# A two-layer graph network on one core: TensorE picks six columns of a turn in the first stage, and the picked group moves in the layer stages

## The edit

In the first stage the last six columns of a turn (26 to 31) are picked and 26 gathered; they cross from the seventh group into the eighth and fill a second PSUM bank. In the layer stages four columns are still picked, now those of the seventh group (24 to 27), and the eighth is gathered. In the first stage VectorE makes its matrices after columns 0 to 18 of a turn, before the change after 4 to 22. The spread of the next turn's numbers stays behind the store of the seventh group. Tiles for the numbers and matrices grow from 512 to 768 columns.

```diff
-PICK = RING - 1
+TURN = RING * G
+PICK = RING - 2
+WIDE = 8
+FIRST_PICK = (26, PICK * G, PICK * G)
+PICKED = (TURN - 26, G, G)
+SPREAD_MAX = PICKED[0] * P
-AFTER_V = {4 + t: t for t in range(len(PICK_V))}
+AFTER_V = [{shift + t: t for t in range(len(PICK_V))} for shift in (0, G, G)]
...
-        pulled_to = ps_c.rearrange("p (j f) -> p j f", j=G)
+        pulled_to = [b.rearrange("p (j f) -> p j f", j=G) for b in (ps_c, ps_o[0])]
...
+        def is_picked(q, c):
+            return FIRST_PICK[q] <= c < FIRST_PICK[q] + PICKED[q]
...
 # SyncE, in the turn
-                        if s == PICK - 1:
+                        if s == RING - 2:
                             sp.wait_ge(matched_a, ...)
-                            sp.dma_start(spread[:], turns_of[bass.ds(i + 1, 1)]...
+                            sp.dma_start(spread[:, 0:PICKED[q] * P], turns_of[bass.ds(i + 1, 1)]...
...
 # GpSimd
-                    if n % RING == PICK:
+                    mine = [j for j in range(G) if not is_picked(q, n % RING * G + j)]
+                    if not mine:
                         continue
-                    for j in range(G):
+                    for j in mine:
...
 # ScalarE and VectorE make matrices of PICKED[q] * P columns
+                w = PICKED[q] * P
...
 # TensorE
-                        for j in range(G):
+                        for j in range(PICKED[q]):
                             for c in range(3):
-                                last = nc.tensor.matmul(pulled_to[:, j], ...
+                                last = nc.tensor.matmul(pulled_to[j // G][:, j % G], ...
...
 # VectorE, first stage
+                                p = s * G + j - FIRST_PICK[0]
+                                if p == 0 and j:
+                                    dve.wait_ge(pulled, i + 1)
                                 dve.wait_ge(scanned, done)
...
-                                    in1=pulled_to[:, j] if s == PICK else rows[:, s, j],
+                                    in1=pulled_to[p // G][:, p % G] if p >= 0 else rows[:, s, j],
...
-                            if s * G + j in AFTER_V:
-                                match(q, i, AFTER_V[s * G + j])
+                            if s * G + j in AFTER_V[q]:
+                                match(q, i, AFTER_V[q][s * G + j])
```

More of the change, by code:

```diff
@@ L67 @@
 ROOTED = NQ - 2
-PICK = RING - 1
+TURN = RING * G
[4 more added lines that the diff above has]
+SPREAD_MAX = PICKED[0] * P
+HALVES = 3 * 4 * D // SPREAD_MAX
 MIDDLE = NB * P // 2
@@ L116, in graph_layers @@
         table = [nc.dram_tensor(f"table{q}", (NB * P, D), F32).ap() for q in range(PHASES)]
-        picks = nc.dram_tensor("picks", ((TURNS + 1) * G, P), F16).ap()
+        picks = nc.dram_tensor("picks", ((TURNS + 1) * WIDE, P), F16).ap()
         states = [nc.dram_tensor(f"states{q}", (P * K + 1, D if q == 0 else 4 * D), F32).ap()
@@ L200, in graph_layers @@
         second = sb("second", [P, 5 * BATCH * D * 2])
-        spread = sb("spread", [P, G * P], F16)
-        match_v = sb("match_v", [P, SLOTS_V, G * P], BF16)
-        match_a = sb("match_a", [P, SLOTS_A, G * P], BF16)
+        spread = sb("spread", [P, SPREAD_MAX], F16)
+        match_v = sb("match_v", [P, SLOTS_V, SPREAD_MAX], BF16)
+        match_a = sb("match_a", [P, SLOTS_A, SPREAD_MAX], BF16)
         nothing = sb("nothing", [P, P], BF16)
@@ L220, in graph_layers @@
         turned_h = acc
+        apart = turned[:].rearrange("p r f -> p (r f)")[:, 0:HALVES * SPREAD_MAX].rearrange(
+            "p (h f) -> p h f", h=HALVES)
         part = znorm
@@ L252, in graph_layers @@
         ps_c, ps_s = banks[6], banks[7]
-        pulled_to = ps_c.rearrange("p (j f) -> p j f", j=G)
-        spread_p = ps_s[:, 0:G * P // 2].bitcast(F16)
+        pulled_to = [b.rearrange("p (j f) -> p j f", j=G) for b in (ps_c, ps_o[0])]
+        spread_p = ps_s.bitcast(F16)
         lift = [ps[:, s * 3 * 512:(s + 1) * 3 * 512].rearrange("p (a j f) -> p a j f", a=3, j=G)
@@ L391, in nst_turn, with gathers, gathered_before @@
             return 16 * (q * per_stage + n // RING + 1)
+        def is_picked(q, c):
+            return FIRST_PICK[q] <= c < FIRST_PICK[q] + PICKED[q]
+        def gathers(q, s):
+            return sum(not is_picked(q, s * G + j) for j in range(G))
+        def gathered_before(q, s):
+            return 16 * TURNS * sum(gathers(c, s) for c in range(q))
         def per_step(q):
@@ L468, in _ @@
                     sp.wait_ge(picks_a, 1)
-                    sp.dma_start(picks[0:TURNS * G], scaled[0:TURNS * G, 0].bitcast(F16)[:, 0:P]
+                    sp.dma_start(picks[0:TURNS * WIDE], scaled[0:TURNS * WIDE, 0].bitcast(F16)[:, 0:P]
                                  ).then_inc(picks_st, 16)
-                    sp.dma_start(picks[TURNS * G:], scaled[0:G, 0].bitcast(F16)[:, 0:P]
+                    sp.dma_start(picks[TURNS * WIDE:], scaled[0:WIDE, 0].bitcast(F16)[:, 0:P]
                                  ).then_inc(picks_st, 16)
                     sp.wait_ge(picks_st, 32)
-                    turns_of = picks.rearrange("(i j) p -> i (j p)", j=G)
-                    sp.dma_start(spread[:], turns_of[0:1].to_broadcast([P, G * P])
-                                 ).then_inc(spread_in, 16)
+                turns_of = picks.rearrange("(i j) p -> i (j p)", j=WIDE)[
+                    :, (FIRST_PICK[q] % WIDE) * P:(FIRST_PICK[q] % WIDE + PICKED[q]) * P]
+                if q == 1:
+                    sp.wait_ge(spread_in, 16 * (TURNS + 1))
+                if q < 2:
+                    sp.dma_start(spread[:, 0:PICKED[q] * P], turns_of[0:1].to_broadcast(
+                        [P, PICKED[q] * P])).then_inc(spread_in, 16)
                 view = states[q][0:P * K].rearrange("(p k) f -> p k f", k=K)
@@ L485, in _ @@
                                      ).then_inc(stored[g], 16)
-                        if s == PICK - 1:
+                        if s == RING - 2:
                             sp.wait_ge(matched_a, i * len(PICK_A) + (q * TURNS + 1) * len(PICK_A))
-                            sp.dma_start(spread[:], turns_of[bass.ds(i + 1, 1)].to_broadcast(
-                                [P, G * P])).then_inc(spread_in, 16)
+                            sp.dma_start(spread[:, 0:PICKED[q] * P],
+                                         turns_of[bass.ds(i + 1, 1)].to_broadcast(
+                                             [P, PICKED[q] * P])).then_inc(spread_in, 16)
             for b, (n, m) in enumerate(BATCHES):
@@ L608, in _ @@
             act.wait_ge(picks_t, 1)
-            nc.scalar.copy(scaled[0:TURNS * G, 0].bitcast(F16)[:, 0:P], ps_o[0][0:TURNS * G, 0:P]
+            nc.scalar.copy(scaled[0:TURNS * WIDE, 0].bitcast(F16)[:, 0:P], ps_o[0][0:TURNS * WIDE, 0:P]
                            ).then_inc(picks_a, 1)
@@ L632, in spread_turn @@
                 act.wait_ge(matched_v, i * len(PICK_V) + (q * TURNS * len(PICK_V) + 1))
-                act.wait_ge(spread_in, i * 16 + 16 * (q * TURNS + 1))
-                nc.scalar.copy(ps_s[:, 0:G * P // 2], spread[:].bitcast(F32)).then_inc(spread_a, 1)
+                act.wait_ge(spread_in, i * 16 + 16 * (q * TURNS + min(q, 1) + 1))
+                nc.scalar.copy(ps_s[:, 0:PICKED[q] * P // 2],
+                               spread[:, 0:PICKED[q] * P].bitcast(F32)).then_inc(spread_a, 1)
             def match(q, i, u):
@@ L639, in match @@
                 turn = i * len(PICK_A) + q * TURNS * len(PICK_A)
-                act.wait_ge(used_a, turn + (u + SLOTS_A - 1))
-                nc.scalar.activation(turned[:, u % 2], spread[:], ACT.Square,
+                if HALVES == 1 and u == 0:
+                    act.wait_ge(used_a, turn + SLOTS_A)
+                else:
+                    act.wait_ge(used_a, turn + (u + SLOTS_A - 1))
+                if HALVES == 1 and u:
+                    act.wait_ge(matched_a, turn + u)
+                w = PICKED[q] * P
+                nc.scalar.activation(apart[:, u % HALVES, 0:w], spread[:, 0:w], ACT.Square,
                                      bias=node_h[:, b:b + 1]).then_inc(square_a, 1)
                 act.wait_ge(square_a, turn + (u + 1))
-                nc.scalar.activation(match_a[:, u % SLOTS_A], turned[:, u % 2], ACT.Relu,
+                nc.scalar.activation(match_a[:, u % SLOTS_A, 0:w], apart[:, u % HALVES, 0:w], ACT.Relu,
                                      bias=ones[:, 0:1], scale=-1.0).then_inc(matched_a, 1)
@@ L707, in _ @@
                             act.wait_ge(pulled, i + (TURNS * (l + 1) + 1))
-                            source = pulled_to
+                            source = pulled_to[0]
                         else:
-                            act.wait_ge(gathered[g], i * (16 * G) + 16 * G * (TURNS * (l + 1) + 1))
+                            act.wait_ge(gathered[g], i * (16 * G) + (
+                                gathered_before(l + 1, g) + 16 * G))
                             source = rows[:, g]
@@ L834, in _ @@
             pe.wait_ge(picks_v, 1)
```

(34 more changed lines are left out.)

## The computation

```python
# stage 0
msg = norm[:, None] * h[src];  out = h + segment_sum(msg, dst)
x = x + relu(out @ W.T + b);   h = relu(layernorm(x))
# each of two layers
m = concat([h[dst], h[src]]) per tower @ W_pre + b_pre
mean, mean2 = segment_sum(m) / deg, segment_sum(m * m) / deg
mn, mx = segment_min(m), segment_max(m)
comb = concat([h, aggs, aggs * amp, aggs * att])      # aggs: mean, mn, mx, std
x = x + (comb @ W_post + b_post) @ W_lin + b_lin
x = x + gelu(layernorm(x) @ W1 + b1) @ W2 + b2
```

## Baseline

| what | value |
|---|---|
| median of 3 runs | 1868.01 us (1865.19 to 1869.57) |
| the profiled execution's own time, its span | 1871.99 us, 1870.2 us |
| busy: GpSimd, VectorE, TensorE, ScalarE | 61%, 74%, 60%, 49% of the span |
| chain that ended last: GpSimd, "issue" | 42%, 19% |
| gathers of table rows, all stages | 1092, 965 ns each |
| columns of the first stage end on VectorE at | 511.9 us |
| spread to landing, second stage, median | 5.6 us |
| mean granted TensorE clock | 0.797 |

### Profiler output for the unedited kernel

How to read it: one execution, slowest core, us unless ns; L and a number is a source line. 1 busy time by engine, 2 the same in 40 slices (tenths; PEclk the granted TensorE clock), 3 DMA queues, 4 the chain that set the end, 5 groups by cost and what they waited for, 6 DMA issues and landing times.

```text
span 1870.2 us, 43308 instructions
## 1 busy us (share of the span) xinstructions
PE 1114.0 (60%) x13511; PEld 973.0 (52%) x13511; DVE 1376.1 (74%) x3957; ACT 907.5 (49%) x1654; POOL 1136.8 (61%) x1184
## 2 busy tenths in 40 slices
PE   3376556556555456557556558945664655664688
PEld 1365555556423346546546447634654654654576
DVE  7465544554446799999989937869999999997472
ACT  5332122132133566556556537435655656654563
POOL 1777777777650777777777541037777777774400
PEclk8588778788756778878878859977887887887699
DMA  4454444444411587887888741027778778777401
GB/s 125 110 138 115 116 116 118 116 117 115 110 40 50 186 321 293 297 301 294 296 298 297 287 140 45 13 70 255 287 290 310 288 287 312 287 291 270 124 24 36
DMA packets 157479, 354.54 MB, mean 190 GB/s; under 512 B 32380, under 2 KB 105981, under 8 KB 130799
## 3 DMA queue, kind: packets, MB, share of 16 engines
q1 hardware_dynamic: 113695, 265.93, 38.5%
q0 software_dynamic: 40128, 87.57, 18.1%
q10 hardware_dynamic: 3600, 0.40, 0.2%
HBM read 101.26 MB, written 252.53 MB: 189 GB/s over the span
## 4 chain that ended last, share of the span: by engine, by line
POOL 42%; issue 19%; PE 14%; DVE 9%; ACT 7%; DMA 7%; DVEq 1%; ACTq 1%; SPq 0%; POOLq 0%
POOL rows L525 41%; DMA rows<-table,src_i 4%; PE ps L905 3%; PE ps L974 2%; PE ps L963 2%; DVE state L1272 2%; PE ps L1003 2%; PE ps L883 1%; DVE state L1278 1%; PE ps L1013 1%; ACT turned L787 1%; DVE state L1286 1%; DVE match_v L1247 1%; DMA states<-state 1%; PE ps L930 1%
## 5 line engine op out<-in xcount | busy, mean ns | idle before, releaser
L525 POOL DMA_INDIRECT rows<-table,src_i x1092 | 1053.5, 965 | 521.3 <-issue 321.5
L905 PE MATMUL ps<-second,match_v 128*128 128x128 bf16 x8892 | 649.0, 234 | 82.0 <-DVE match_v L1247 80.7
L905 PEld LDWEIGHTS ps<-second,match_v 128*128 128x128 bf16 x8892 | 578.4, 106 | 132.0 <-DVE match_v L1247 117.9
L1272 DVE SCALAR_TENSOR_TENSOR state<-state,lim,ps 128x256 f32<-128x256 f32 x832 | 393.8, 473 | 52.3 <-ACT ps L716 47.3
L1278 DVE SCALAR_TENSOR_TENSOR state<-state,keep,ps 128x256 f32<-128x256 f32 x832 | 394.8, 475 | 0.0
L1247 DVE TENSOR_SCALAR match_v<-ps,node_f 128x512 bf16<-128x512 f16 x741 | 354.5, 478 | 16.4 <-PE ps L905 16.1
L902 PE MATMUL ps<-second,nothing 128*128 128x512 bf16 x39 | 23.7, 608 | 501.9 <-DVE match_v L1247 501.9
L902 PEld LDWEIGHTS ps<-second,nothing 128*128 128x128 bf16 x39 | 4.0, 104 | 515.3 <-DVE match_v L1247 515.3
L1286 DVE SCALAR_TENSOR_TENSOR state<-state,keep,rows 128x128 f32<-128x128 f32 x364 | 126.5, 348 | 183.3 <-DMA rows<-table,src_i 170.3
L641 ACT ACTIVATE turned<-spread,node_h 128x512 f32<-128x512 f16 x234 | 166.9, 713 | 174.6 <-PE ps L905 172.1
L714 ACT ACTIVATE ps<-rows 128x512 f32<-128x512 f32 x182 | 108.0, 594 | 220.1 <-DMA rows<-table,src_i 134.8
(11 more groups left out here) (242 smaller groups left out, 1105.3 us busy)
## 6 DMA issues: line engine op xcount, KB each, us to landing
states<-state SPq DMA_DIRECT2D x208, 1024.0 KB
states<-state SPq DMA_DIRECT2D x104, 256.0 KB
rows<-table,src_i POOLq DMA_INDIRECT x1092
spread<-picks SPq DMA_DIRECT2D x40, 128.0 KB, 5.3
table<-second SPq DMA_DIRECT2D x12, 256.0 KB, 2.3
table<-own SPq DMA_DIRECT2D x5, 320.0 KB, 3.5
out<-cur SPq DMA_DIRECT2D x6, 256.0 KB, 2.3
rows<-states,end_i POOLq DMA_INDIRECT x75, 3.6
```

The source lines that it names most:

```text
L525: pool.indirect_dma_start(rows[:, n % RING, j], None, table[q], bass.IndirectOffsetOnAxis(ap=src_i[:, k:k + 1], axis=0)).then_inc(gathered ...
L905: last = nc.tensor.matmul(pulled_to[:, j], chosen[:, j * P:(j + 1) * P], split[:, b, c], start=False, stop=False)
L1272: nc.vector.scalar_tensor_tensor(out=state[:, g, j, 0:2 * D].rearrange("p (a f) -> p a f", a=2), in0=state[:, pg, pj, 0:2 * D].rearrange(" ...
```

## Forecast, written ahead of the run

The prediction took a closed loop of 34.4 us a turn to bound the first stage, and 28 gathers to stay in the layer stages. 1868 us plus 4.5 (first stage) plus 4.5 (layer stages) gave 1877 us, range 1857 to 1890.

## On the chip

New time over old: 1.0183, so slower.

The changed kernel takes 1901.11 us (median; 1900.2 to 1903.16) against 1867.05 us before: ratio 1.0183, 95% interval [1.0165, 1.0201]. That is 1.8% longer and clear of the noise; whether it reaches 2% the interval leaves open. The profiled execution took 1900.26 us, its span is 1898.2 us.

The account below looks back on a forecast made before the run.

Parts of the forecast that it names:

- Gathers set the pace of the first stage: First stage: 28 gathers take GpSimd 34.7 us a turn, 26 take 32.2 us.
- That gain: First stage: the 32 us that 13 turns with 26 gathers would give back, expected not to arrive.
- The loop: First stage: from one pull through picked columns, spread, landing, copy and match to the next pull, 34.4 us a turn.
- the first stage loses 4.5 us: First stage: last copy starts 5.5 us later, rest of the turn about 1 us shorter, so about 4.5 us lost.
- the slow part of the pull: First stage: the first 33 of a turn's 450 matmuls run at the slow rate after a pause, 94 ns each.
- The fast rate of 57 ns: First stage: the matmuls of a pull behind the first 33 take 57 ns each; whole pull 27.5 us.
- the 5.5 us forecast for the last copy: First stage: with twelve loops the last copy of the spread starts at 485.0 us instead of 479.5.
- the delay shows once at each stage's end: Layer stages: VectorE gets the picked group about 2.2 us later; turns stay near 35 us, 4.5 us lost in all.
- the slack of ScalarE's copy behind the spread's landing: Layer stages: the copy at 835.83 us has about 2.2 us of slack, so the turn stays near 35 us.
- The way to the other side: First stage: TensorE keeps its high clock over the 7 us pause, loop 32.7 us, kernel 1855 us; chance of faster 0.22.

Follow-up runs that it names:

- the layers' half: Against the kernel before, only the layer stages changed (seventh group picked, eighth gathered), the first stage as before: 1890.47 us, ratio 1.0101.

## Review

### Why the prediction had the direction and missed the size

The kernel was forecast at 1877 us, between 1857 and 1890, and took 1901.11 us. The main cause of the measured 34 us is that the change made VectorE and the next turn wait for the end of TensorE's pull (the matmuls that pick the columns of a turn), in two places. In the first stage, which alone costs 15 us (1882.84 us with only that half changed) where 4.5 were forecast, the spread of the next turn's numbers waits for two picked columns; issued one group earlier there, the kernel took 1877.89 instead of 1901.11 us. In the layer stages, which alone cost 22 us (1890.47 us) where again 4.5 were forecast, VectorE stands 2.25 us a turn before the picked group, and has no such time to spare.

**Gathers set the pace of the first stage, and 26 of them would give 32 us back.** The first half held for the kernel before: from 110 to 460 us VectorE waited 147.0 us for gathered rows. The second held for GpSimd alone. With the spread issued earlier its last gather of the stage started 32.2 us sooner than before the change, but VectorE waited for no gather and ended the stage only 14.3 us sooner. The turn of 32.55 us equals 26 gathers at 1.25 us by chance; TensorE's pull (27.9 us) and the pause behind it (4.6 us) give it by themselves.

**That gain doesn't arrive, because pull, picked columns, spread, landing, copy and next pull form a loop.** Right, and shown by that same run: nothing changed but the point of issue, the landing stayed at 3.9 us, and the first stage ended 28.1 us sooner than in the changed kernel.

**The loop is 34.4 us, and the first stage loses 4.5 us.** The turn laid out in the trace is 34.43 us, with a pull of 27.5 us as forecast. The mean of the eleven later turns is 34.85 us. The term that was too small is the slow part of the pull: the first 54 matmuls were put at 4.3 us, from one pull of the trace before; over ten pulls of the changed kernel they took 4.15 to 5.72 us, 4.76 in the mean. The trace before showed that spread already: its first 36 matmuls took 3.25 to 4.05 us in the pulls after 110 us, and the 3.39 us that were read are among the shorter. That the pull of this one turn came out at 27.5 us is in part luck. The fast rate of 57 ns was read from a row of 36 weight loads (PEld, 2.05 us), while matmuls start 56 ns apart, so 417 of them were put at some 0.5 us too much; and some 0.6 us were left for the bias matmuls, which take 0.61 us at the front of the pull and 0.49 us at its end. The second thing missed is the first turn, 39.4 us: the copy was made at 71.57 us, but the first match came only at 75.98, when VectorE had finished splitting the table. In the kernel before, the first two turns were short (32.2 and 25.0 us), since gathers had run ahead; a closed loop can't use such a lead. The first turn's 5.0 us over the forecast loop and eleven times 0.45 us, less the 0.6 us by which the first copy came earlier, are the 9.3 us that lie between the 5.5 us forecast for the last copy and the 14.8 us found; the stage ended 13.8 us later.

**In the layer stages the turn stays near 35 us, and the delay shows once at each stage's end, 4.5 us in all.** This is the step that failed: 15 us between the two traces and 22 us with that half alone. The 2.2 us by which the picked group comes later was right (2.25 us of standing in the trace). What it was held against was wrong: the slack of ScalarE's copy behind the spread's landing. That copy did come to wait, 12 times and 13.4 us in the second stage where before it waited twice and 3.6 us, but this was not what cost the time: with the spread issued earlier in the layers too, the copy waited for no landing and turns were 35.6 us still. The 2.25 us should have been held against VectorE's own time. VectorE's 64 column steps and 19 matches take 32.9 us of a turn (ten turns of the second stage less its waits, in both traces), and 28 gathers come every 35.0 us. What VectorE waited before the change (20.9 us in the stage) was, for the most part, what this pace left over. Now it waits 2.25 us for the pull in each of the 13 turns, and 32.9 and 2.25 us are more than 35.0: with some 0.3 us of other waits, turns are 35.4 us behind the first one, 35.7 us with it. It falls behind the gathers turn by turn, and at the stage's end it was 24.8 us behind the last gather instead of 13.9. With the matches three columns earlier the pull ended nearly in time, VectorE was 12.6 us behind the last gather, and the kernel took 1849.02 instead of 1873.55 us; the same edit in the kernel before gave only 7 us (1862.73 us), so 18 of those 24.5 us belong to the wait.

**The way to the other side: TensorE keeps its high clock over a pause of 7 us.** It didn't: the pull at 286.67 us began at a granted clock of 0.50. Nor did it over a shorter pause: with the spread issued earlier, pauses were 4.4 to 5.1 us, and the first 54 matmuls of a pull still took 4.2 to 5.5 us where 54 later in a pull take 3.2.

What stays open: in four traces with late matches and the seventh group picked, the third stage took 649.1 to 653.1 us. Nearly all of that lies before its first gather, which starts 165.5 to 169.2 us after the end of the second stage; the gathers span 458.5 to 459.2 us in all four. Why that stretch varies was not looked into. It has a part in the size of the layers' half, 18.9 us between its own trace and that of before, 22 us by the medians, as the trace of before is an execution 4 us above its median.

### What to carry to other kernels

Before work is moved from an engine that sets the pace to another, write down the ring that its result closes, from one hand-over to the same one a turn later, with landings and copies in it; here it was 34.4 us against a pace of 32.5, and issuing one transfer a group earlier left a loop of 32.5 us. When a turn then comes out at the pace of some engine, look whether anyone waits for that engine before calling it the limit. A wait of 2.25 us that is added to an engine in every turn is to be held against that engine's own free time in a turn (here 35.0 less 32.9 us), not against the slack of the transfer that one happened to look at. A stage's first turn and the lead that a faster engine has built up deserve a term of their own.

### What the runs showed of the hardware

In the first stage every pull started at TensorE's low clock, after pauses of 4.4 to 13 us. Busy time and granted clock from 110 to 460 us of that stage (the clock is the number before the last two): before (pauses of 7.4 to 13 us), the changed kernel (about 7 us), and with the spread earlier (4.4 to 5.1 us). Then one pull of the changed kernel, its start and the rest.

```profile
110.00:460.00 350.00, 208.10 (x3145) 197.87 (x3143) 179.96 (x523) 92.90 (x136) 264.98 (x280) 0.82 0.46 117
```

```profile
110.00:460.00 350.00, 278.03 (x4540) 270.80 (x4540) 210.26 (x510) 115.70 (x131) 249.14 (x262) 0.89 0.41 115
```

```profile
110.00:460.00 350.00, 304.26 (x4954) 296.77 (x4953) 226.23 (x548) 125.11 (x141) 264.77 (x279) 0.92 0.45 121
```

```profile
286.67:289.00 2.33, 2.33 (x19) 1.99 (x20) 1.77 (x5) 2.26 (x4) 1.72 (x3) 0.50 0.20 56
290.00:313.70 23.70, 23.70 (x428) 23.70 (x425) 15.58 (x38) 7.49 (x8) 16.45 (x18) 1.00 0.34 98
```

The mean granted clock rises (0.82, 0.89, 0.92) because TensorE works for more of the turn, while each pull still begins slowly: after a pause of 4.57 us its first 54 matmuls took 4.24 us, after one of 7.12 us 4.48. A granted clock of 0.50 is the level of 1.2 GHz, 1.00 that of 2.4 GHz. In the pull at 321.10 us the first 22 matmuls start 106 to 107 ns apart, and those behind them 55 to 56 ns. The Trainium skill, page "TensorE: Matmul & The Clock Gate", section "Wait — 56ns, not 53.3ns?", has 55.6 ns start to start for 128 columns at the high clock and 106.7 ns at the low one. The trace agrees with both within 1%.

The slow start varies by 1.6 us from pull to pull in one execution (4.15 to 5.72 us for the same 54 matmuls). In this closed loop it goes into the turn: pulls with the longest slow start were followed by the next one after 35.8 and 35.7 us, those with the shortest after 34.3 and 34.4 us.
